# Weight preparation moved into running stages, seams overlapped, finished tiles' steps queued later, and a second PSUM bank in the attention

**Profiler page.** One profiled execution on the slowest core, in us unless ns is written; L12 is line 12 of the kernel. 1 busy time (PEld: TensorE's weight loads), 2 busy tenths in 40 slices (PEclk: granted clock), 3 DMA queues, 4 the chain that ended last, 5 costly groups with the idle time before them and its releaser, 6 DMA issues.

```text
span 3104.2 us, 33857 instructions; the slowest of 8 cores (3080.0 to 3104.2 us)
## 1 busy us (share of the span) xinstructions
PE 2124.0 (68%) x11262; PEld 1008.9 (33%) x11460; DVE 1953.8 (63%) x3319; ACT 1578.9 (51%) x2363; POOL 1175.5 (38%) x1431
## 2 busy tenths in 40 slices
PE   3777300378988989889886037777778368777776
PEld 1333100233443444434432013444445123333332
DVE  3565368498888788888762834666667344455544
ACT  1333266166554655556542614666668245555555
POOL 4455300216555464554545032111110333444444
PEclk9999755599999999999998568999998589989998
DMA  4333373200010111110003423344434911222111
GB/s 136 108 109 112 126 243 116 71 28 35 34 68 28 55 55 41 55 41 28 35 34 114 160 68 59 83 88 89 89 86 86 215 64 55 82 82 82 55 41 68
DMA packets 137462, 249.94 MB, mean 81 GB/s; under 512 B 74654, under 2 KB 80798, under 8 KB 136268
## 3 DMA queue, kind: packets, MB, share of 16 engines
q1 hardware_dynamic: 128504, 236.22, 24.9%
q0 software_dynamic: 5984, 5.24, 1.2%
q10 hardware_dynamic: 2804, 6.31, 0.6%
HBM read 176.96 MB, written 75.50 MB: 81 GB/s over the span
## 4 chain that ended last, share of the span: by engine, by line
PE 34%; DVE 31%; POOL 13%; ACT 9%; DMA 6%; issue 5%; SPq 1%; another core or an unknown queue 0%; POOLq 0%; ACTq 0%; DVEq 0%
PE c_psH L711 7%; PE c_psO L817 5%; PE b_psP L1086 5%; PE f_psO L1342 4%; DVE c_cv L726 3%; DVE c_cv L723 3%; DMA b_xs<-x 2%; POOL b_xs L1015 2%; PE a_psY L348 2%; DVE c_w L493 1%; DMA c_wst<-c_w1t 1%; PE f_psH L1430 1%; DVE c_mxb L750 1%; PE b_psP L1107 1%; DVE c_rt L490 1%
## 5 line engine op out<-in xcount | busy, mean ns | idle before, releaser
L711 PE MATMUL c_psH<-c_xqT,c_w 128*128 128x512 bf16 x1970 | 497.7, 394 | 85.7 <-DVE c_cv L726 75.6
L711 PEld LDWEIGHTS c_psH<-c_xqT,c_w 128*128 128x128 fp8e4 x2048 | 199.9, 100 | 343.1 <-issue 139.4
L717 ACT ACTIVATE c_cv<-c_psH,c_cw 128x512 f32<-128x512 f32 x256 | 174.9, 683 | 243.1 <-PE c_psH L711 243.0
L1435 ACT ACTIVATE f_hs<-f_psH,f_b 128x512 bf16<-128x512 f32 x256 | 171.9, 684 | 226.2 <-PE f_psH L1430 226.2
L723 DVE SCALAR_TENSOR_TENSOR c_cv<-c_psH,c_cw,c_cv 128x510 f32<-128x510 f32 x256 | 189.0, 738 | 151.3 <-ACT c_cv L717 149.6
L1147 ACT ACTIVATE b_pr<-b_psS,b_nb,b_scl 128x128 bf16<-128x128 f32 x512 | 192.1, 464 | 155.5 <-DVE b_nb L1143 154.9
L1015 POOL TENSOR_SCALAR b_xs<-b_xs,b_mv 128x1024 f32<-128x1024 f32 x32 | 91.0, 2844 | 470.9 <-DVE b_mv L1013 470.9
L817 PE MATMUL c_psO<-c_w,c_h2a 128*128 128x512 fp8e4 x1024 | 246.6, 386 | 0.0
L817 PE MATMUL c_psO<-c_w,c_h2b 128*128 128x512 fp8e4 x1024 | 241.4, 384 | 1.1 <-DVE c_h2b L807 1.1
L1342 PE MATMUL f_psO<-b_terno,o_cqT 128*128 128x512 fp8e4 x512 | 157.0, 464 | 74.2 <-DVE o_cqT L1336 74.2
L800 ACT ACTIVATE c_ur<-c_uf,cmagic 128x512 f16<-128x512 f32 x256 | 180.2, 712 | 40.4 <-POOL c_uf L793 38.4
(11 more groups left out here) (273 smaller groups left out, 4631.8 us busy)
## 6 DMA issues: line engine op xcount, KB each, us to landing
a_xs<-x SPq DMA_DIRECT2D x32, 512.0 KB, 5.0
x<-a_xs SPq DMA_DIRECT2D x32, 512.0 KB, 3.3
c_wst<-c_w1t SPq DMA_DIRECT2D x4, 4096.0 KB, 36.7
c_wst<-c_w2t SPq DMA_DIRECT2D x4, 4096.0 KB, 19.7
c_xs<-x SPq DMA_DIRECT2D x32, 512.0 KB, 3.3
c_xr<-x SPq DMA_DIRECT2D x32, 512.0 KB, 3.2
x<-c_xr SPq DMA_DIRECT2D x32, 512.0 KB, 2.6
b_xs<-x SPq DMA_DIRECT2D x8, 2048.0 KB, 9.9
```

Source lines behind the costliest of these rows:

```text
L711: t = p.op("tensor", lambda E, c=c: E.matmul(h[:], w1[:, c, 128 * i:128 * (i + 1)], xqT[b][:, c, :], start=(c == 0), stop=(c == 7)), after ...
L717: conv_t[(k, i)] = p.op("scalar", lambda E: E.activation(a[:], h[:], AF.Identity, scale=cw[:, 1, i:i + 1]), after=[t, silu_t.get((k, i - 4 ...
L1435: h_t[g] = p.op("scalar", lambda E: E.activation(hs[g % 8][:], psH[b][:], AF.Gelu_apprx_tanh, bias=b1[:, i:i + 1]), after=[t, t_b2, q_mm[g ...
```

**Starting point.**

| what | us |
|---|---|
| time, median of three runs | 3132.8 (3106.3 to 3208.1) |
| the profiled execution's own time | 3106.1 |
| its span on the slowest core | 3104.2 |
| PE (TensorE) busy | 2124.0, 68% |
| DVE (VectorE) busy | 1953.8, 63% |
| ACT (ScalarE) busy | 1578.9, 51% |
| POOL (GpSimd) busy | 1175.5, 38% |
| moved by DMA | 249.9 MB, mean 81 GB/s |

**Computes.**

```python
def L0_attn(t):                    # linear recurrence
    x = t * rsqrt(mean(t * t) + 1e-4) * norm_w
    state = scan(decay * state + x @ W_in.T + b_in)          # 256 states
    return t + state @ W_out.T + b_out + x @ W_skip.T + b_skip

def bit_linear(x, w):              # activations to 8-bit steps per token, weights to -1, 0, 1
    s = 1 / max(mean(abs(w)), 1e-5)                          # of the whole matrix
    return act_quant(x) @ (clip(round(w * s), -1, 1) / s).T

def L0_ffn(x):                     # w1: 4096x1024, w2: 1024x4096
    h = silu(depthwise_conv3(bit_linear(x, w1)))             # conv along the tokens
    return bit_linear(h, w2)

def L1_attn(x):                    # wq, wk, wv, wo: 1024x1024 each
    q, k, v = (bit_linear(rmsnorm(x), w) for w in (wq, wk, wv))
    a = softmax(q @ k.T / 8)       # between the 16 heads of one token
    return bit_linear(rmsnorm(swap(a @ v)), wo)

def L1_ffn(x):
    return gelu(x @ U1 @ V1 + b1) @ U2 @ V2 + b2
```

**Change tried.**

- w1 and w2 are read in pieces of 128x1024 (512 KB in HBM) through a ring of six buffers. In the recurrence stage three pieces are handled per tile: the sums of w1, then rounds of w1 between sums of w2. The rounds of w2 (loaded a second time, as w1 is) run in the feed-forward stage's first window, one per block. A sum is now always on ScalarE; a round is one ScalarE and two VectorE operations, as before.
- The edge tokens are computed inside the first feed-forward window.
- wq, wk, wv and wo are summed in the last up-projection window (k = 7) and rounded in the window after it.
- The next stage's first loads, statistics and centring run ahead of the barrier, in buffers that outlive the stages.
- In the recurrence each tile's steps are split and listed in later tiles' turns; in the feed-forward stage a finished tile's steps are listed one, two and three blocks later.
- In the attention the product with the values goes to two PSUM banks in turn, one of them shared with the transposes of the quantised input.
- In the tail some steps are listed one or two slots later, and tiles 1 and 3 use another PSUM buffer.

```diff
 # recurrence: the turn of tile n
-    for n in range(NT + 1):
-        if n + 4 < NT:
-            stats(n + 4)
-        if n + 1 < NT and (n + 1) % 4 != 0:
-            skip(n + 1)
-        if n < NT:
-            outer(n)
-        if n + 4 < NT:
-            turn(n + 4)
-            if n % 4 == 3:
-                project(n // 4 + 1)
-                skip(n + 1)
-        if n - 1 >= 0:
-            finish(n - 1)
-            if n + 7 < NT:
-                fetch(n + 7)
+    steps = [("sum", 0, n) for n in range(32)] + [("sum", 1, n) for n in range(6)]
+    for n in range(32):
+        steps += [("round", 0, n)] + ([("sum", 1, n + 6)] if n < 26 else [])
+    stream = fw.run(steps, ring, ring_free, [b[:] for b in rt],
+                    [b[:] for b in scr], t_wk, 2)
...
+    for n in range(NT + 4):
+        if n + 5 < NT:
+            norm(n + 5)
+        if 1 <= n <= NT:
+            rescale(n - 1)
+        if 3 <= n < NT + 3:
+            put(n - 3)
+            if n + 9 < NT:
+                fetch(n + 9)
...
+        for _ in range(3):
+            next(stream, None)
+        if n + 6 < NT:
+            stats(n + 6)
+        if n + 1 < NT:
+            skip(n + 1)
+        if n < NT:
+            outer(n)
+        if n + 5 < NT:
+            turn(n + 5)
+        if n < NT:
+            join(n)
+        if n + 2 < NT and n % 4 == 2:
+            project(n // 4 + 1)
+        if 2 <= n < NT + 2:
+            leave(n - 2)
+        if n < NT:
+            finish(n)
+        if n >= 30:
+            for i in range(2 * n - 60, 2 * n - 58):
+                lead.normalise(i)

+class TernaryWeights:
...
+    def run(self, steps, ring, ring_free, rt, scr, out_free, lag, ahead=False):
...
+        def fetch(j):
+            _, w, n = steps[j]
+            load[j] = p.copy("sync", "%s_w%d" % (self.pref, j % R), ring[j % R], self.src[w][n],
+                             after=[emptied[j - R] if j >= R else ring_free[j % R]])
+        def read(j):
...
+            if kind == "sum":
+                read_t[j] = scr_t[sl] = p.op("scalar", lambda E: E.activation(
+                    scr[sl], st, AF.Abs, accum_out=self.acc[w][:, n:n + 1]),
+                    after=[load[j], scr_t[sl]] + out_free)
...
+            else:
+                read_t[j] = p.op("scalar", lambda E: E.activation(
+                    st, st, AF.Identity, bias=self.com.cround[:],
+                    scale=self.rscale[:, w:w + 1]), after=[load[j], self.rs_t[w]])
+        def settle(j):
...
+            if kind == "round":
+                emptied[j] = t = p.op("vector", lambda E: E.tensor_scalar(
+                    rt[r], st, -ROUND, 1.0, ALU.add, ALU.min),
+                    after=[read_t[j], rt_free[r]] + out_free)
+                rt_free[r] = self.done[w][n] = p.op("vector", lambda E: E.tensor_scalar(
+                    self.dst[w][n], rt[r], -1.0, None, ALU.max, saturate=False),
+                    after=[t] + out_free)
+            if j + R < len(steps):
+                fetch(j + R)
...
+        for j in range(len(steps) + lag):
+            if j >= lag:
+                settle(j - lag)
+            if j < len(steps):
+                read(j)
+            yield

 # feed-forward: the turn of block i in window k
             if k < NWIN:
                 up(k, i)
+            if k == 0:
+                if i == 1:
+                    edge_quant()
+                if i == 3:
+                    edge_turn()
+                if 5 <= i < 21:
+                    edge_up(2 * (i - 5))
+                    edge_up(2 * (i - 5) + 1)
+                if i % 4 == 1 and 9 <= i < 25:
+                    edge_conv((i - 9) // 4)
+                for c in edge_k.get(i, ()):
+                    edges(0, c)
+                next(stream, None)
...
             if k < NWIN:
                 taps(k, i)
+            if at_end(k, i, 1):
+                tile_stats(*at_end(k, i, 1), ended[number(k, i, 1)])
+            if at_end(k, i, 2):
+                tile_norm(*at_end(k, i, 2))
...
+            if at_end(k, i, 1):
+                tile_scale(*at_end(k, i, 1))
+            if at_end(k, i, 3):
+                tile_out(*at_end(k, i, 3))
             if i >= 8 and 0 <= k - 1 < NWIN:
                 down(k - 1, i - 8)
...
+            if k == NWIN - 1:
...
+                if i >= 4:
+                    next(stream)
+                    if i % 6 == 0:
+                        next(stream)
+            if k == NWIN:
...
+                if i >= 3:
+                    next(stream, None)
...
+            if k == NWIN and i == 8:
...
+                front.fetch(0, need)
+                front.fetch(1, need)
+            if k == NWIN and 14 <= i < 32 and i % 2 == 0:
+                front.quant(0, (i - 14) // 2)

 # attention: the product with the values
     def weigh(q):
         tile, g0, m = q // 4, 4 * (q % 4), q // 2
+        name = "psX" if q % 2 and (q + 7) % 16 not in (12, 14) else "psA"
+        o = psA[name == "psX"]
...
-                psA[:, j, :], prT[m % 2][:, 4 * (q % 2) + j, :], vg[tile % 6][:, g0 + j, :],
+                o[:, j, :], prT[m % 2][:, 4 * (q % 2) + j, :], vg[tile % 6][:, g0 + j, :],
                 start=True, stop=True),
-                after=[prT_t[m], vg_t[tile], free["psA"]], sig=(j == 3))
+                after=[prT_t[m], vg_t[tile], free[name]], sig=(j == 3))
...
-        free["psA"] = norm_t[q]
+        free[name] = norm_t[q]
```

More of the change, by code:

```diff
@@ L229, in build_l0_attn @@
     bst = [sb(stk, nc, "a_bst%d" % i, [128, 2, 6], F32) for i in range(4)]
-    pv = [sb(stk, nc, "a_pv%d" % i, [128, 8], F32) for i in range(10)]
+    pv = [sb(stk, nc, "a_pv%d" % i, [128, 8], F32) for i in range(12)]
     po = [sb(stk, nc, "a_po%d" % i, [128, 5], F32) for i in range(3)]
@@ new lines, in ffn_weights, with attn_weights @@
+def ffn_weights(p, stk, com, dram):
+    w1 = sb(stk, p.nc, "c_w1", [128, 8, 4096], FP8)
+    fw = TernaryWeights(p, stk, com, "c", [
+        [dram["w1_t"][128 * (n // 4):128 * (n // 4 + 1), 1024 * (n % 4):1024 * (n % 4 + 1)]
+         for n in range(32)],
+        [dram["w2_t"][128 * n:128 * (n + 1), :] for n in range(32)]])
+    fw.dst[0] = [w1[:, n // 4, 1024 * (n % 4):1024 * (n % 4 + 1)] for n in range(32)]
+    return w1, fw
+def attn_weights(p, stk, com, dram, w1):
+    order = ("o", "q", "k", "v")
+    flat = w1[:].rearrange("p c f -> p (c f)")
+    tern = {nm: flat[:, 8192 * i:8192 * (i + 1)].rearrange("p (c e) -> p c e", e=1024)
+            for i, nm in enumerate(order)}
+    aw = TernaryWeights(p, stk, com, "b", [
+        [dram["w%s_t" % nm][128 * c:128 * (c + 1), :] for c in range(8)] for nm in "qkvo"])
+    aw.dst = [[tern[nm][:, c, :] for c in range(8)] for nm in "qkvo"]
+    return tern, aw
@@ L638, in ffn_windows @@
     ps_free = {"X": None, "R": None, "H": [None, None], "O": [None, None]}
-    conv_t, silu_t, resid, aggr_t = {}, {}, {}, {}
+    conv_t, silu_t, resid = {}, {}, {}
+    spare = h2[1][:].rearrange("p c t -> p (c t)")
+    xe = xr[1][0:48]
+    ze = uf[0][0:48].rearrange("p c t -> p (c t)").bitcast(F16)
+    qe = uf[1][0:48].rearrange("p c t -> p (c t)").bitcast(BF16)
+    he = [uf[2][:].rearrange("p c t -> p (c t)")[:, 0:384].rearrange(
+        "p (c e k) -> p c e k", c=8, k=3)]
+    hs = [uf[3][:].rearrange("p c t -> p (c t)")[:, 128 * i:128 * (i + 1)].rearrange(
+        "p (c e) -> p c e", c=8) for i in range(2)]
@@ new lines, in ffn_windows, with edge_load @@
+    edge_s, he_t, hs_t = {}, [None], [None, None]
+    def edge_load():
+        t_z = p.op("vector", lambda E: E.memset(xe, 0.0))
+        for w in range(NWIN):
+            t0 = 512 * w
+            lo = t0 if w % 4 == 0 else t0 - 1
+            hi = t0 + 512 if w % 4 == 3 else t0 + 513
+            r0 = 6 * w + (1 if w % 4 == 0 else 0)
+            p.copy("sync", "c_xe", xe[r0:6 * w + 3, :], x_in[lo:t0 + 2, :], after=[t_z])
+            edge_s["ld"] = p.copy("sync", "c_xe", xe[6 * w + 3:6 * w + 3 + hi - t0 - 510, :],
+                                  x_in[t0 + 510:hi, :], after=[t_z])
@@ new lines, in edge_quant @@
+    def edge_quant():
+        t_ld = [edge_s["ld"]]
+        for i in range(2):
+            t = p.op("vector", lambda E, i=i: E.bn_stats(
+                ste[:, i, :], xe[:, 512 * i:512 * (i + 1)]), after=t_ld)
+        t = p.op("vector", lambda E: E.bn_aggr(ve[:, 0:2], ste[:]), after=[t])
+        t = p.op("vector", lambda E: E.tensor_scalar(
+            xe, xe, ve[:, 0:1], None, ALU.subtract), after=[t])
+        t = p.op("vector", lambda E: E.reduce_max(
+            ve[:, 2:3], xe, axis=AX.X, apply_absolute_value=True), after=[t])
+        g = "gpsimd"
+        t = p.op(g, lambda E: E.tensor_scalar(ve[:, 3:4], ve[:, 1:2], 1e-5, None, ALU.add),
+                 after=[t])
+        t = p.op(g, lambda E: E.tensor_tensor(
+            ve[:, 4:5], ve[:, 3:4], com.expo[0:48, 0, 0:1], ALU.pow), after=[t, com.ready])
+        t = p.op(g, lambda E: E.tensor_tensor(ve[:, 5:6], ve[:, 2:3], ve[:, 4:5], ALU.mult),
```

(153 more changed lines are left out.)

732 lines of the change are left out of this document (360 added, 372 removed).

**Forecast.** Weight preparation with TensorE idle before the feed-forward stage and the attention was taken as the bound. Terms: -260 - 120 - 50 + 55 + 15 + 10 - 27 - 25 = -402 us from 3106 us, about 2705 us, range 2620 to 2810.

**Effect.** New time over old: 0.832, so faster.

The kernel went from 3109 us to 2588 us: ratio 0.832, 95% interval 0.830 to 0.835. (All times from here on are medians of the runs in which neither die was slowed; for one experiment only two such runs exist.)

What follows compares the result with a forecast made beforehand.

Steps and rivals of the forecast that it cites:

- the starts of the attention and the tail: Start-up of the attention and the tail: perhaps 50 us more would be saved.
- waits inside the stages: TensorE's waits for the taps and for the attention's single bank: 27 and 25 us would be saved.
- The seams: Stretches before the feed-forward stage and the attention: weight preparation, edge tokens and first quantising leave, saving 260 and 120 us.
- The first feed-forward window, window 0, growing by 55 us: First feed-forward window, VectorE busy 94.4 of 100 us: w2's rounds add 44 us, the edges some 10.
- The recurrence growing by 15 us: Recurrence stage: ScalarE's added operations and 50 MB more reading fit narrowly, costing 15 us net of its better order.
- The small matrices for 10 us: Last feed-forward windows: preparing the four small matrices there costs perhaps 10 us.
- Half of TensorE's 55 us wait for the taps: Feed-forward up-projection: later statistics take VectorE's waits out of the taps; half of 55 us counted, saving 27 us.
- The second bank for 25 us: Attention: a second bank meets 81 us of waiting, most of it replaced by another wait; 25 us saved.
- The strongest way to end slower: Streamed pieces stall tiles behind them, DMA saturates in the recurrence, all 380 us return: 3170 us; slower by over 2%, 0.01.

**Why the direction was right and the size was wrong.**

The forecast was 2705 us from 3106; the kernel takes 2588. It counted 380 us of weight preparation and edge work going off the path, with 80 us returning, 50 us for the starts of the attention and the tail, and only 52 us for waits inside the stages. The main cause of the miss is that last term: inside the feed-forward windows 1 to 7, the attention and the tail, the kernel gained 90 + 106 + 104 = 300 us of its 520 us with hardly less work to do, and only some 50 of the 300 lie at those two starts (90 us ahead of the attention's first product with the values became 69, 92 us ahead of the tail's first hidden block 64). The cause there is the place of steps in the engines' queues. Putting back only the feed-forward tiles' steps made the kernel 109 us slower, only the attention's load and statistics order 114 us, only the tail's slots 94 us: 317 us together.

That the total was no further off is partly luck. The forecast took 50 us too much off the first seam and let 50 us too little return in the recurrence and the last down-projection; these two errors hid 100 us of the roughly 200 us that it was short inside the stages.

- **The seams: about right before the returns.** Two stretches between stages, of 259 and 156 us with TensorE nearly idle, became 49 and 30; the forecast had taken 260 us off the first and 120 off the second. It took too much off the first: 49 us stay, since the recurrence's last tiles, the last roundings of w1 and the first quantising still run there with TensorE nearly idle.
- **The first feed-forward window, window 0, growing by 55 us: right.** It went from 114 to 168 us, with VectorE busy 104 us before and 157 after: this stretch, where VectorE was already busy 0.92 of the time, grew by what VectorE was given. With the rounds of w2 listed ahead of it the window took 130 us, so they cost 38 us and the edge tokens about 16.
- **The recurrence growing by 15 us: it grew by 33.** The load fitted: 233 GB/s at 0.69 of the DMA engines' time. The tile turns were what got longer: with the pieces listed ahead they took 260 us, with them inside 322. The forecast charged the pieces "net of better order"; the two parts are 62 us for the pieces and 29 us gained from 289.
- **The small matrices for 10 us: 42 us.** The last down-projection went from 83 to 125 us. VectorE's busy time in it rose from 34 to 100 us, ScalarE's from 32 to 66 and GpSimd's from 55 to 84. TensorE waited there 26.7 us for VectorE's quantised hidden values, against 1.1 before. The attention's first quantising runs in this stretch as well as the small matrices' rounds; no run separates the two, so how much of the 42 us is due to which stays open.
- **The overlap as a whole.** For w1 and w2 the forecast's terms give 260 - 55 - 15 = 190 us; putting their pieces ahead of the stages, with nothing beside them, cost 122 us. The Trainium skill, page "Perfetto Trace Analysis", section "Optimization Strategy", says that a kernel whose limiting engine changes over time may gain from interleaving those stretches. The runs agree, at 122 us here, a little over half of the 223 us (170 ahead of the recurrence and 53 in the seam) that the pieces took with nothing beside them.
- **Half of TensorE's 55 us wait for the taps (the convolution's multiply-adds), 27 us: wrong by a factor of four.** The step that failed was to price the effect by half of the wait of TensorE that one row names. The steps blocked ScalarE: 128.5 us of waiting for GpSimd's scale in windows 1 to 7 before, 20.7 after, 121.1 with the steps put back. The next operation in ScalarE's queue behind that wait was the next block's convolution, in the trace before all 26 times. With the steps put back TensorE stood idle 88 us of these windows in place of 17, its matmuls took 24 us more in all (mean granted clock 0.97 in place of 1.00), and the last down-projection took 17 us more. The row shows the idle time alone, and of the wait that it names 15 us were left, not half. The Trainium skill, page "PSUM — Partial Sum Buffer", section "Engine vs sequencer instructions", calls the queues of ScalarE, VectorE and GpSimd strict FIFO; the 128.5 us and their return agree. One such wait in the trace before shows what the clock added: after 4.93 us of idle time TensorE's next eight matmuls took 3.57 us in place of 1.89 (granted clock 0.62 from 858 to 864 us, 1.00 in the 6 us before):

```profile
851.80 1.89 PE L711 MATMUL c_psH<-c_xqT,c_w 128*128 128x512 bf16 x8 [0.45 <-DVE c_cv L726]
...
860.34 3.57 PE L711 MATMUL c_psH<-c_xqT,c_w 128*128 128x512 bf16 x8 [4.93 <-DVE c_cv L726]
```

- **The second bank for 25 us: the wrong mechanism.** TensorE waited 84.7 us for VectorE to empty the one bank, so the bank looked like the limit. With one bank put back the kernel lost 13 us. With both banks, but the next window's load late, it lost 62 us; with the window's statistics in the old order too it lost 114 us and the attention took 573 us, as before the change. VectorE had stood 56.3 us at a load issued only as its statistics began, and 35.8 us at GpSimd's centring; the bank was only where TensorE noticed it. The change also moves that load a whole window ahead (a line that the cut diff does not show); the forecast had no term for it.
- **The tail was not priced**, but for a part of its start. It fell from 667 to 563 us. With its steps listed one to three slots earlier, as before, it took 661 us, VectorE's settling waited 95.3 us for ScalarE's rounding in place of 33.0, and the whole kernel took 2682 us, 94 us more.

The strongest way to end slower, each streamed piece stalling the tiles behind it and DMA saturating, did not come: the tile turns paid 62 us for the pieces. No run undid the edge tokens' move or the second seam's overlap alone; the second seam's 126 us, less the 42 us of the last down-projection, are read from the two traces.

**What to carry to other kernels.**

A row that says TensorE waits for a buffer names the last link only: before pricing a second buffer, look at what the emptying engine itself was waiting for just ahead, since a load issued in the slot that reads it, or a step listed right behind its producer, blocks everything behind it in that queue. List a cross-engine chain so that each step's input is ready when its turn comes; here undoing that cost 317 us in three runs, more than the 207 us net that moving the weight preparation gave by the two traces. Price hidden work by the busy share of the stretch that takes it in: the rounds of w2 cost 38 us of the 53 they take alone in the window where VectorE was nearly full, and the other pieces 62 us of the 170 they take alone in the recurrence, where VectorE had been busy 0.57 of the time and ScalarE 0.31.

**What the runs showed of the hardware that was not expected.**

- **Reading weights reached 333 GB/s per core with all eight cores at it (307 to 336 on the others).** From 170 to 220 us of the run with the w1 and w2 pieces ahead of the recurrence, on its slowest core, the DMA engines were busy 1.00 of the time:

```profile
170.00:220.00 50.00, 0.00 (x0) 0.00 (x0) 25.83 (x37) 36.64 (x43) 0.00 (x0) 0.50 1.00 333
```

The Trainium skill, page "HBM Reference", section "Specifications (TRN2)", gives some 358 GB/s for each core of a pair when both stream; this row stays a little under it.

- **VectorE's roundings took longer beside GpSimd's wide operations.** The same operation to FP8, 694 ns in the recurrence, has means of 1004 and 945 ns from 1386 to 1545 us, the last down-projection and the seam behind it:

```profile
L561 DVE TENSOR_SCALAR c_w<-c_xq 128x1024 fp8e4<-128x1024 bf16 x16 | 16.1, 1004 | 0.6
L561 DVE TENSOR_SCALAR c_w<-c_zt 128x1024 fp8e4<-128x1024 bf16 x16 | 15.1, 945 | 0.6
```

The trace of the kernel after has 96 of these roundings. All 16 that took 1.40 us or more began while GpSimd was in an operation on 128x512 or 128x1024 elements; of the 80 others, at 0.69 to 0.73 us, two did. One of the 16:

```profile
390.98 3.46 POOL L638 TENSOR_SCALAR c_xs<-c_xs,c_mv 128x1024 f32<-128x1024 f32 x1 [0.18 <-DVE c_mv L631]
...
391.46 1.49 DVE L561 TENSOR_SCALAR c_w<-a_rt 128x1024 fp8e4<-128x1024 bf16 x1
```

The Trainium skill, page "SBUF — State Buffer", section "SBUF: two separate sides", describes a port pair that VectorE and GpSimd lock against each other for a whole instruction. That the two slow each other fits the trace, where GpSimd's operation of this row took 3.46 us and has a median of 2.85; the whole instruction does not, since in 5 of the 16 the rounding ended over 1 us before GpSimd's operation did. That a port is the cause is not shown: no run separates it.
